# Cross attention stream: order of the score, key and small products, and where the second attention's weights are prepared

**Profile.** How to read it: one execution, slowest core, us unless ns; L and a number is a source line. 1 busy time by engine, 2 the same in 40 slices (tenths; PEclk the granted TensorE clock), 3 DMA queues, 4 the chain that set the end, 5 groups by cost and what they waited for, 6 DMA issues and landing times.

```text
span 414.4 us, 8328 instructions
## 1 busy us (share of the span) xinstructions
PE 379.1 (91%) x2800; PEld 281.6 (68%) x2800; DVE 252.5 (61%) x536; ACT 258.2 (62%) x507; POOL 198.6 (48%) x271
## 2 busy tenths in 40 slices
PE   4769989999999998889999999989999999999991
PEld 2446656667777675556676656877888888888871
DVE  1653456676756674635456668428877777777730
ACT  2544897767677686765777457244666666666630
POOL 5158969989798886630000002750144443434232
PEclk9988999999999999999999999999999999999997
DMA  7545989899998987744299998334133333333222
GB/s 218 180 76 108 190 175 188 171 200 222 166 208 163 216 194 135 168 76 63 72 321 370 386 363 268 130 109 114 28 51 51 53 53 54 51 53 52 28 25 27
DMA packets 99211, 59.87 MB, mean 144 GB/s; under 512 B 70593, under 2 KB 91969, under 8 KB 99169
## 3 DMA queue, kind: packets, MB, share of 16 engines
q1 hardware_dynamic: 94976, 54.01, 53.2%
q0 software_dynamic: 4192, 5.32, 8.4%
HBM read 28.87 MB, written 13.66 MB: 103 GB/s over the span
## 4 chain that ended last, share of the span: by engine, by line
PE 62%; ACT 10%; POOL 8%; DVE 7%; issue 6%; DMA 5%; SPq 1%; POOLq 0%; ACTq 0%; DVEq 0%
PE bank L1118 30%; PE quad L1118 26%; POOL routed_rows L456 4%; ACT prob L546 3%; PE bank L1414 3%; POOL p L406 2%; DVE negmax L764 2%; ACT v_hi L470 2%; DMA wv<-in_L_xattn_Wv 1%; PE bank L1435 1%; ACT kT L525 1%; DMA pT<-p 1%; DVE v_lo L733 1%; POOL p L403 1%; ACT L546 1%
## 5 line engine op out<-in xcount | busy, mean ns | idle before, releaser
L463 POOL DMA_INDIRECT out<-yrow,xrow x23 | 45.7, 1988 | 87.5 <-ACT yrow L687 67.2
L406 POOL TENSOR_TENSOR p<-prob,p 128x512 f16<-128x512 f32 x64 | 71.8, 1122 | 5.4
L546 ACT ACTIVATE prob<-quad,negmax 128x257 f32<-128x257 f32 x128 | 53.8, 477 | 24.1 <-DVE negmax L764 23.8
L733 DVE TENSOR_TENSOR wl<-wgu,wh 128x1024 fp32r<-128x1024 f32 x46 | 54.4, 1222 | 13.9 <-ACT wh L470 10.7
L470 ACT ACTIVATE wh<-wgu 128x1024 fp32r x46 | 46.1, 1050 | 25.6 <-PE quad L1118 25.4
L403 POOL TENSOR_SCALAR p<-prob 128x512 f16<-128x512 f32 x64 | 39.8, 623 | 36.0 <-ACT prob L546 29.3
L456 POOL DMA_INDIRECT routed_rows<-xrows,sl_i x16 | 15.9, 996 | 80.9 <-DVE xrows L1052 76.3
L733 DVE TENSOR_TENSOR v_lo<-bank,v_hi 128x512 f16<-128x512 f32 x32 | 22.0, 688 | 48.4 <-ACT v_hi L470 48.4
L1118 PE MATMUL quad<-kT,qm 64*128 64x257 f32 x256 | 45.1, 432 | 6.4 <-ACT prob L546 3.5
L1118 PE MATMUL bank<-cT,wk 128*128 128x257 f32 x128 | 43.5, 429 | 7.7 <-DMA cT<-in_ctxT 6.0
L764 DVE TENSOR_REDUCE negmax<-quad 128x2 f32<-128x514 f32 x64 | 43.2, 683 | 5.1 <-PE quad L1118 4.6
(11 more groups left out here) (205 smaller groups left out, 759.3 us busy)
## 6 DMA issues: line engine op xcount, KB each, us to landing
attended<-un SPq DMA_DIRECT2D x32, 132.0 KB, 2.2
wide<-attended SPq DMA_DIRECT2D x8, 528.0 KB, 4.0
cT<-in_ctxT SPq DMA_DIRECT2D x8, 514.0 KB, 4.4
wgu<-in_L_ffn_gate_proj_w SPq DMA_DIRECT2D x8, 512.0 KB, 11.4
wgu<-in_L_ffn_up_proj_w SPq DMA_DIRECT2D x8, 512.0 KB, 11.2
wdn<-in_L_ffn_down_proj_w SPq DMA_DIRECT2D x8, 512.0 KB, 8.4
routed_rows<-pad_row SPq DMA_DIRECT2D x1, 3036.0 KB, 15.9
xrow<-routed_rows SPq DMA_DIRECT2D x23, 132.0 KB, 2.1
```

Source lines behind the costliest of these rows:

```text
L406: pool.tensor_tensor(out=p16[n % 2][:, h, 1, :, :], in0=prob[n % 4][:, h2, 0:256], in1=p16[n % 2][:, h, 0, :, :], op=ALU.subtract).then_in ...
L463: pool.indirect_dma_start(out, bass.IndirectOffsetOnAxis(ap=xrow[n % NR][:, E:E + 1].bitcast(I32), axis=0), yrow[n % 2][:, :], None, compu ...
L546: act.activation(prob[m % 4][:, g, :], quad[:, g, 0:LK], ACT.Exp, bias=negmax[m % 4][:, g:g + 1]).then_inc(exps, 1)
L733: return dve.tensor_tensor(out=o, in0=i0, in1=i1, op=op)
```

**Timings so far.**

| what | value |
|---|---|
| time, median of 3 runs | 416.29 us (414.93 to 418.13) |
| profiled execution, its own time | 416.26 us |
| profiled execution, span | 414.4 us |
| mean granted TensorE clock | 0.986 |
| busy: PE, ACT, DVE, POOL | 379.1, 258.2, 252.5, 198.6 us |
| chain that ended last, share by engine | PE 62%, ACT 10%, POOL 8%, DVE 7%, issue 6%, DMA 5% |
| `exp_` on ACT (L546), mean | 477 ns, four a batch |
| `k_out` on ACT (L525), mean | 480 ns, two a batch |
| `split` on POOL (L403 and L406), mean | 623 and 1122 ns, each twice a batch |
| weights squared on ACT (L599), mean | 442 ns, eight in all; 227 ns more for each sum |
| weights scaled on POOL (L439), mean | 476 ns, eight in all |

**Task.**

```python
# x (32, 32, 256), ctx_512 (32, 257, 128): 32 batches, 16 heads of 16
x = x + xattn(layernorm(x), ctx_512, ctx_512, Wq, bq, Wk, bk, Wv, bv, Wo, bo)   # the stage that changes
x = x + attn(layernorm(x), gain, w_q, w_k, w_v, w_o)                            # normalised weights
x = x + ffn(layernorm(x), ...)                                                  # 8 experts, 2 a token, and a shared one

def xattn(q, k, v, ...):
    qh, kh, vh = heads(q @ Wq + bq), heads(k @ Wk + bk), heads(v @ Wv + bv)
    attn = softmax(qh @ kh.T / sqrt(16), axis=-1)
    return concat(attn @ vh) @ Wo + bo
```

**Modification.** The two halves of a batch's scores follow each other on TensorE. Keys are made one batch further ahead (`k_(n + 5, ...)` instead of `k_(n + 4, ...)`), one half on each side of `v_`. The small products stand in two places of an iteration: `middle`, behind `u_`, and `end`, behind the last key. Three of four `u_` results are copied out by VectorE (`u_rows`) instead of ScalarE. The four `w4_` transposes go from batches 12, 13, 16 and 17 to 18, 22, 26 and 27; their squares on ScalarE from four each in batches 3 and 4 to one each in batches 3 to 10; their scaling on GpSimd from four each in batches 8 and 9 to two each in batches 13 to 16. The reading of a tile's context moves from j = 1 to j = 0. Waits follow the new order.

```diff
-W4T = 3
+W4N = (18, 22, 26, 27)
 # GpSimd
-                    if n in (8, 9):
+                    if 13 <= n < 17:
+                        w = n - 13
                         pool.wait_ge(w4_rt, 1)
-                        for w in (2 * n - 16, 2 * n - 15):
 ...
 # ScalarE
+                k_out(4, 0)
+                k_out(4, 1)
                 for n in range(B - 3):
                     t, j = divmod(n, 4)
-                    u_out_(n)
                     exp_(n + 3, 0)
-                    if n + 4 < B:
-                        k_out(n + 4, 0)
-                    if t >= 2 and j == 0:
+                    if j == 2:
+                        u_out_(n)
+                    if j == 3 and t + 2 < NT:
+                        lnt_out_(t + 2)
+                    exp_(n + 3, 1)
+                    if t >= 2 and j == 1:
                         cc_out_(t - 2)
-                    if n + 4 < B:
-                        k_out(n + 4, 1)
-                    exp_(n + 3, 1)
+                    if n in W4N:
+                        ...
+                    if n + 5 < B:
+                        k_out(n + 5, 0)
                     if n + 4 < B:
                         v_hi_(n + 4)
-                    if j == 2 and t + 2 < NT:
-                        lnt_out_(t + 2)
+                    if n + 5 < B:
+                        k_out(n + 5, 1)
 ...
-                    if n in (3, 4):
-                        for w in (2 * n - 6, 2 * n - 5):
-                            for o in range(2):
-                                act.activation(wsq[:, w, o, :], ...)
-                    if n == 4:
+                    if 3 <= n < 11:
+                        w, o = divmod(n - 3, 2)
+                        act.activation(wsq[:, w, o, :], ...)
+                    if n == 11:
 # VectorE
+                def u_rows(n):
+                    dve.wait_ge(U_ps, n + 1)
+                    wait(dve, un_out[n % 4], 16 * (n // 4))
+                    dve.tensor_copy(un[n % 4][:, 0:4 * UW], bank[7][:, 0:4 * UW]).then_inc(u_out, 1)
 ...
+                    if t >= 2 and j == 2:
+                        x2_(t - 2)
+                    if t >= 1 and j == 3:
+                        last_key(t - 1)
                     max_(n + 3, 0)
-                    if j == 0 and 1 <= t and t + 1 < NT:
-                        v_lo_(n + 3)
-                    if t >= 1 and j == 2:
-                        sums_(t - 1)
-                        last_key(t - 1)
+                    max_(n + 3, 1)
+                    if j != 2:
+                        u_rows(n)
+                    if t >= 1 and j == 0 and t + 1 < NT:
+                        masked_q(t + 1)
                     if t >= 1 and j == 3:
                         cat_(t - 1)
-                    max_(n + 3, 1)
 ...
+                    if t >= 1 and j == 1:
+                        sums_(t - 1)
 # TensorE
                 for n in range(B - 3):
                     s_(n + 3, 0)
+                    s_(n + 3, 1)
                     u_(n)
+                    middle(n)
+                    if n + 5 < B:
+                        k_(n + 5, 0)
                     if n + 4 < B:
-                        k_(n + 4, 0)
-                    s_(n + 3, 1)
-                    inner(n)
-                    if n + 4 < B:
-                        k_(n + 4, 1)
                         v_(n + 4)
-                    outer(n)
+                    if n + 5 < B:
+                        k_(n + 5, 1)
+                    end(n)
```

More of the change, by code:

```diff
@@ L317, in _ @@
                     sp.dma_start(u_dram[t, P * j:P * j + P, :], un[j][:, :]).then_inc(un_out[j], 16)
-                    if j == 1 and t + 2 < NT:
+                    if j == 0 and t + 2 < NT:
                         sp.wait_ge(V_ps, 4 * t + 4)
@@ L434, in _ @@
                         pool.tensor_copy(clb[:, :, :], clT[:, :].rearrange("p (b a) -> p b a", a=1).to_broadcast([P, B, S])).then_inc(cl_ok, 1)
-                    if n in (8, 9):
+                    if 13 <= n < 17:
+                        w = n - 13
                         pool.wait_ge(w4_rt, 1)
-                        for w in (2 * n - 16, 2 * n - 15):
-                            for o in range(2):
-                                pool.tensor_scalar(out=wraw[:, w, o, :], in0=wraw[:, w, o, :], scalar1=wsc[:, w, o:o + 1], scalar2=1.0,
-                                                   op0=ALU.mult, op1=ALU.mult).then_inc(w4_n, 1)
+                        for o in range(2):
+                            pool.tensor_scalar(out=wraw[:, w, o, :], in0=wraw[:, w, o, :], scalar1=wsc[:, w, o:o + 1], scalar2=1.0,
+                                               op0=ALU.mult, op1=ALU.mult).then_inc(w4_n, 1)
                     if 6 <= n < 26:
@@ L576, in _ @@
                 exp_(2, 1)
+                k_out(4, 0)
+                k_out(4, 1)
                 for n in range(B - 3):
                     t, j = divmod(n, 4)
-                    u_out_(n)
                     exp_(n + 3, 0)
-                    if n + 4 < B:
-                        k_out(n + 4, 0)
-                    if t >= 2 and j == 0:
-                        cc_out_(t - 2)
-                    if n + 4 < B:
-                        k_out(n + 4, 1)
-                    exp_(n + 3, 1)
+                    if j == 2:
[4 more added lines that the diff above has]
+                    if t >= 2 and j == 1:
+                        cc_out_(t - 2)
+                    if n in W4N:
+                        i = W4N.index(n)
+                        act.wait_ge(w4_ps, i + 1)
+                        copy(w4T[:, i % 2, 2 * (i // 2):2 * (i // 2) + 2, :], bank[4][:, :].rearrange("p (w o) -> p w o", w=2)).then_inc(w4_ok, 1)
+                    if n + 5 < B:
+                        k_out(n + 5, 0)
                     if n + 4 < B:
                         v_hi_(n + 4)
-                    if j == 2 and t + 2 < NT:
-                        lnt_out_(t + 2)
+                    if n + 5 < B:
+                        k_out(n + 5, 1)
                     if n == 23:
@@ L595, in _ @@
                         act.wait_ge(ld_m, 64)
-                    if n in (3, 4):
-                        for w in (2 * n - 6, 2 * n - 5):
-                            for o in range(2):
-                                act.activation(wsq[:, w, o, :], wraw[:, w, o, :], ACT.Square, accum_out=wss[:, w, o:o + 1]).then_inc(w4_sq, 1)
-                    if n == 4:
+                    if 3 <= n < 11:
+                        w, o = divmod(n - 3, 2)
+                        act.activation(wsq[:, w, o, :], wraw[:, w, o, :], ACT.Square, accum_out=wss[:, w, o:o + 1]).then_inc(w4_sq, 1)
+                    if n == 11:
                         act.wait_ge(w4_sq, 8)
                         act.activation(wsc[:, :, :], wss[:, :, :], ACT.Sqrt).then_inc(w4_dev, 1)
[L603 to L606, removed]
                     if n == B - 5:
                         n2_out_(0)
+                cc_out_(NT - 3)
                 n2_out_(1)
@@ L887, in _ @@
                     t, j = divmod(n, 4)
+                    if t >= 2 and j == 2:
+                        x2_(t - 2)
+                    if t >= 1 and j == 3:
+                        last_key(t - 1)
                     max_(n + 3, 0)
-                    if j == 0 and 1 <= t and t + 1 < NT:
-                        v_lo_(n + 3)
-                    if t >= 1 and j == 2:
-                        sums_(t - 1)
-                        last_key(t - 1)
+                    max_(n + 3, 1)
[3 more added lines that the diff above has]
+                        masked_q(t + 1)
                     if t >= 1 and j == 3:
                         cat_(t - 1)
-                    max_(n + 3, 1)
[L897 to L905, removed]
+                    if n == 1:
                         dve.wait_ge(BO_ps, 1)
@@ L908, in _ @@
                         tt(bo_f[:, :], bank[4][:, 0:E], bo[:, :], ALU.add).then_inc(bo_ok, 1)
-                    if n == 5:
+                    if n + 4 < B:
+                        v_lo_(n + 4)
+                    if j == 1 and t + 2 < NT:
+                        first_rows(t + 2)
+                    if n == 12:
                         dve.wait_ge(w4_dev, 1)
@@ L914, in _ @@
                                           op1=ALU.mult).then_inc(w4_rt, 1)
-                    if t >= 2 and j == 1:
+                    if t >= 2 and j == 2:
                         x2_stats(t - 2)
+                    if t >= 1 and j == 1:
+                        sums_(t - 1)
                     if n == 22:
@@ L1124, in k_ @@
                         wait(pe, k0_out, m)
-                    elif m < 4:
+                    elif m < 5:
                         wait(pe, k1_out, m)
                     else:
-                        pe.wait_ge(u_out, m - 3)
+                        pe.wait_ge(u_out, m - 4)
                     mm(bank[6 + f][:, 0:LK], wk[:, f * P:(f + 1) * P], cT[m // 4 % 2][:, m % 4, :]).then_inc((K0_ps, K1_ps)[f], 1)
```

(46 more changed lines are left out.)

**Forecast.** The prediction took TensorE as the limit in the middle of the stream. Savings of 4 us (paired halves), about 1 us (w4 transposes) and about 1 us (spread squares) summed to 6 us, giving 410.3 us, range 406.0 to 416.5.

**After the run.** Change in run time: +0.6%.

The change made the kernel slightly slower: 418.42 us (median of 42 runs) against 415.78 us, a ratio of 1.006 with a 95% interval of 1.0041 to 1.008. The profiled execution has a span of 418.5 us, against 414.4 before.

What follows compares the result with a forecast made beforehand.

Steps and rivals of the forecast that it cites:

- third term: ScalarE's early stretch: spreading the eight squares and their sums shortens the part where ACT leads, about 1 us.
- no tight loop: New order within a batch: maxima, exponentials and key copies fit into 5 us, VectorE sharing the sums' copies.
- first term: TensorE's score halves paired: 0.20 us less a batch, 5.8 us over 29 iterations, two thirds counted, 4 us.
- second term: TensorE mid-stream: two of four w4 transposes, 0.44 us each, move to the less busy end, about 1 us.
- The rival: GpSimd in batches 13 to 16 and VectorE lose 0.5 us most iterations: 421 us; slower by over 1%, 0.11.
- the rival's other half: VectorE waits for the wide row transfer half a batch earlier and holds up the maxima behind it.

Runs made afterwards that it cites:

- both waits repaired: Kernel after the change, with the weights' squares and scales four batches earlier and the context read back at j = 1: 408.45 us, ratio 0.9787 to the kernel before.

**Why the prediction was wrong.**

The forecast was 410.3 us, faster by 6 us; the kernel took 418.42 us, 0.6% more than before.

The main cause is a wait that spreading the weights made. The squares, one a batch up to batch 10, put the row scales into VectorE's iteration 12, behind the maxima of batch 15; GpSimd, which splits the probabilities in order, asks for them right behind batch 13. It stood still for 7.2 us, batch 14's transposes were issued late, and TensorE idled 4.7 us and then lost about 1.7 us at a lower clock (an estimate from the granted clock of 0.64 over 4.8 us). The weighted sum of batch 13 still began 0.9 us earlier than in the kernel before, that of batch 15 4.9 us later. With the scales four batches earlier alone the kernel took 410.65 us; with GpSimd's scaling moved two batches later alone, 411.53 us; and the spread of the weights alone, put into the kernel before, made that 6.4 us slower (422.02 us).

Point by point:

- The step that failed is the third term of the sum: "Spreading the eight squares and their sums on ACT ... shortens the early stretch in which ACT leads the chain: about 1 us". It priced the squares by their time on ScalarE, and put at nothing the wait of the engine that needs their result: 7.2 us of GpSimd and 4.7 us of TensorE. The gain in the early stretch is there, and larger than the term: with the spread of the weights alone, the weighted sum of batch 7 began 32.6 us behind that of batch 0, and 36.2 us in the kernel before. That is 3.7 us; ScalarE's root with its two table loads, which the term left out, had moved out of these batches too. All of it was lost again by batch 15, where this run was 3.1 us behind. The diff shows it without any trace: root at n = 11, VectorE at n = 12, GpSimd at n = 13, while VectorE's iteration n takes the maxima of batch n + 3. The consumer thus runs about two batches ahead of the producer. Before, GpSimd asked at batch 8 for what VectorE wrote in iteration 5, which also stands behind the maxima of batch 8: level, not two behind.
- "The new order seems to close no tight loop" was worked out for maxima, exponentials and key copies; SyncE's queue was not looked at. The context read, moved to j = 0, came 1 us behind the wide read, and the transposes stood behind both. With the context read one batch later alone the kernel took 415.52 us, 2.9 us less.
- The first term, 0.20 us a batch for the paired halves and 4 us in all, was right at the junction, but most of it did not reach the time. The pair takes 1.14 us with its tail in 26 of 29 iterations, and four batches without a longer wait took 17.9 us against 19.9, of which two w4 transposes are 0.9. Yet with both waits repaired, the sixteen batches from 7 to 23 took 77.8 us against 78.3 in the kernel before, though TensorE was busy for 4.4 us less in them (two of the four w4 transposes, which the second term put at about 1 us, are part of that). The prediction rested on TensorE being the limit there. It was, busy for 77.9 of 78.3 us; with less to do it stands idle for 4.4 us instead, and what holds the stream then was not taken apart.
- With both waits repaired the kernel takes 408.45 us, 8 us less than the kernel before in the same comparison and 2 us under the forecast. That the sum nearly fits is luck: of the 7.7 us by which the last weighted sum then begins earlier, 5.8 were won between batches 0 and 7, where the forecast put about 1, and 0.5 between batches 7 and 23, where it put most. The spread of the weights alone, in the kernel before, won 3.7 us there; how the 5.8 divide was not tried apart.
- The rival named GpSimd in batches 13 to 16, the right engine and place, but for its load of 0.95 us a batch. The load costs little: with the load in those same batches, and the scales in time, the kernel took 410.65 us. VectorE's earlier wait for the wide read, the rival's other half, does not appear: between 30 and 185 us the kernel after lists no wait of VectorE for it.

At the junctions the scores meet products of another tile shape. The Trainium skill, "TensorEngine Tiling (Array Packing)", Key Properties, says that changing the tiling mode drains TensorE; the scores use 64 of the 128 rows and their neighbours all 128. The trace agrees: with the halves apart one batch's scores and weighted sum took 2.10 us, together 1.80. That this is the drain, and no other cost of the junction, was not tried apart.

The transposes behind two large reads fit what the Trainium skill, "DMA: Bandwidth & Descriptors", says under Queues, rings and completion order: on each DMA engine, descriptors of one queue are consumed in ring order. In the kernel after, the slowest transpose took 7.8 us to land, the median one 3.2; with the context read moved away, the slowest took 6.7. That the ring order and not a shared engine was the cause was not tried apart.

**What to carry to other kernels.**

When work is spread over the iterations of a pipelined stream, write down for each producer and consumer which item its engine is at, not which iteration index it carries: here index 12 on VectorE stood behind item 15, while index 13 on GpSimd stood at item 13. A value that is read once in the whole kernel can stop an in-order engine for as long as that distance, and everything the engine feeds after it.

When a transfer is moved, look at what else is issued in the same place on that queue. A saving of 0.2 us at a junction is real in the busy time of the engine, but it reaches the time only while that engine stays the limit: here 4.4 us less work of TensorE over sixteen batches became 0.5 us. And one wait of 7 us takes more than that.

**What the runs showed of the hardware.**

A short wait of TensorE can cost more than its length, and its length alone does not decide it. After idling 3.47 and 4.74 us in the kernel after, its granted clock averaged 0.66 and 0.64 over the next 4.7 and 4.8 us; at the second that is 1.7 us lost on top of the 4.74 (an estimate, 4.8 x 0.36). After 3.22 us in the same execution the clock stayed at 1.00. With the scales four batches earlier, an idle time of 2.54 us was followed by 0.64:

```profile
58.70:63.50 4.80, 4.79 (x36) 3.67 (x36) 0.69 (x1) 2.67 (x7) 4.40 (x7) 0.64 0.85 176
```

Taking the halves of the scores apart cost 0.30 us a batch and not the 0.20 that the pair at the head of the stream had shown (two groups of 0.64 against 1.08): the group behind them is shorter too when the weighted sum is followed by keys (0.73 us from start to start) and not by scores (0.82 us).
